# Layer 2's first edge pass: four buffers in place of two, bfloat16 marks, and indices staged for two groups

## The edit

Rows, marks and sums get four buffers in place of two, and so do the two PSUM tiles; the scan's own output keeps two. Marks come from the bfloat16 table `same16` in two transfers of 64 partitions, in place of one transfer from the float32 table `same`. ScalarE copies the indices of two groups and both halves in one instruction, once in two groups, after both groups that used the slot have landed. TensorE transposes the loaded rows before it waits for the gathered ones. The loops take four groups per turn, with the first four and the last ones outside, and the block in which GpSimd sets all semaphores to one goes; waits that only hold from the fourth group on are left out before it.

```diff
-    start_at_one(c, S.values())
-    S.update({f"gathered{s}": c.soft_sem(f"l2_gathered{s}") for s in range(2)})
+    S.update({f"gathered{s}": c.soft_sem(f"l2_gathered{s}") for s in range(4)})
...
-        idx = two("idx", [P, T, 2], I32)
-        q, vr = (two(n, [P, T, 2, D]) for n in ("q", "vr"))
-        fm, a, u = (two(n, [P, UE]) for n in ("fm", "a", "u"))
+        idx = many(2, "idx", [P, 2, 2 * T], I32)
+        q = many(4, "q", [P, T, 2 * D])
+        vr = many(4, "vr", [P, T, 2 * D])
+        marks = many(4, "marks", [P, UE], BF16)
+        a, u = many(2, "a", [P, UE]), many(4, "u", [P, UE])
...
         @block.sync
-                    sp.wait_ge(S["t_up"], g + 1)
-                    waited(sp, S["sync_waited"])
-                    sp.dma_start(vr[s][:, :, :, :].rearrange("p k h d -> p (k h d)"), group_rows(c.src_rows, g))\
-                        .then_inc(S[f"rows_in{s}"], 16)
-                    sp.wait_ge(S["filled"], g + 1)
-                    waited(sp, S["sync_waited"])
-                    sp.dma_start(fm[s][:, :], spread_marks(c.same, g)).then_inc(S[f"fm_in{s}"], 16)
+                if g.late(4):
+                    sp.wait_ge(S["t_up"], g.n - 3)
+                sp.dma_start(vr[g.s][:, :, :].rearrange("p k d -> p (k d)"), group_rows(c.src_rows, g.n))\
+                    .then_inc(S[f"rows_in{g.s}"], 16)
+                if g.late(4):
+                    sp.wait_ge(S["filled"], g.n - 3)
+                half_marks(sp, marks[g.s], c.same16, g, S[f"marks_in{g.s}"])
...
         @block.gpsimd
-                    pool.wait_ge(S["staged"], g + 2)
-                    pool.wait_ge(S["t_up"], g + 1)
-                    waited(pool, S["pool_waited"])
-                    for h in range(2):
-                        for k in range(T):
-                            nc.gpsimd.indirect_dma_start(
-                                q[s][:, k, h, :], None, c.node_rows,
-                                bass.IndirectOffsetOnAxis(idx[s][:, k, h:h + 1], 0)).then_inc(S[f"gathered{s}"], 16)
+                pool.wait_ge(S["staged"], g.q2 + 1)
+                if g.late(4):
+                    pool.wait_ge(S["t_up"], g.n - 3)
+                waited(pool, S["pool_waited"])
+                for h in range(2):
+                    for k in range(T):
+                        nc.gpsimd.indirect_dma_start(
+                            q[g.s][:, k, h * D:(h + 1) * D], None, c.node_rows,
+                            bass.IndirectOffsetOnAxis(idx[g.s // 2][:, h, g.s2 * T + k:g.s2 * T + k + 1], 0))\
+                            .then_inc(S[f"gathered{g.s}"], 16)
...
         @block.tensor
+                pe.wait_ge(S[f"rows_in{g.s}"], 16 * (g.q + 1))
+                if g.late(4):
+                    pe.wait_ge(S["added"], g.n - 3)
+                for k in range(T):
+                    t.transpose(by_tile(vt[g.s][:, :])[:, k, :], vr[g.s][:, k, :], c.ident[:, :])
+                pe.wait_ge(S[f"gathered{g.s}"], 128 * (g.q + 1))
+                for k in range(T):
+                    mm = t.transpose(by_tile(qt[g.s][:, :])[:, k, :], q[g.s][:, k, :], c.ident[:, :])
+                mm.then_inc(S["t_up"], 1)
...
         @block.scalar
+            def stage(m, slot):
+                nc.scalar.copy(idx[slot][:, :, :], c.dsti[:, 0:UNITS * T].rearrange("p (h c) -> p h c", h=2)
+                               [:, :, bass.ds(m * 2 * T, 2 * T)]).then_inc(S["staged"], 1)
+
+            def restage(g):
+
+                if g.s2:
+                    act.wait_ge(S[f"gathered{g.s - 1}"], 128 * (g.q + 1))
+                    act.wait_ge(S[f"gathered{g.s}"], 128 * (g.q + 1))
+                    stage(g.q2 + 2, g.s // 2)
...
         @block.vector
+                v.tensor_tensor_scan(a[g.s2][:, :], marks[g.s][:, :], vt[g.s][:, :], a[1 - g.s2][:, UE - 1:UE],
+                                     ALU.mult, ALU.add).then_inc(S["filled"], 1)
```

More of the change, by code:

```diff
@@ L867, in _ @@
                     .then_inc(done, 1)
-def spread_marks(table, g):
-    return table[0:EP, :].rearrange("(h e) o -> h (e o)", h=2)[:, bass.ds(g * UE, UE)].unsqueeze(1)\
-        .to_broadcast([2, 64, UE])
 def group_rows(table, g):
@@ L1443, in layer2_first, with many @@
     nc = c.nc
-    names = ("pool_waited", "sync_waited", "staged",
-             "t_up", "filled", "added", "rows_in0", "rows_in1", "fm_in0",
-             "fm_in1", "stored0", "stored1")
+    names = ("pool_waited", "staged", "t_up", "filled", "added", "begun",
+             "rows_in0", "rows_in1", "rows_in2", "rows_in3", "marks_in0", "marks_in1", "marks_in2", "marks_in3",
+             "stored0", "stored1", "stored2", "stored3")
     S = {n: c.sem("l2_" + n) for n in names}
-    start_at_one(c, S.values())
-    S.update({f"gathered{s}": c.soft_sem(f"l2_gathered{s}") for s in range(2)})
-    LOOPS = (HU - 4) // 2
+    S.update({f"gathered{s}": c.soft_sem(f"l2_gathered{s}") for s in range(4)})
     with ExitStack() as local:
[L1452 to L1456, removed]
-        idx = two("idx", [P, T, 2], I32)
-        q, vr = (two(n, [P, T, 2, D]) for n in ("q", "vr"))
-        fm, a, u = (two(n, [P, UE]) for n in ("fm", "a", "u"))
-        qt, vt = ([local.enter_context(nc.psum_tensor(f"l2_{n}{s}", [P, UE], F32)) for s in range(2)]
+        def many(n, name, shape, dt=F32):
+            return [local.enter_context(nc.sbuf_tensor(f"l2_{name}{s}", shape, dt)) for s in range(n)]
+        idx = many(2, "idx", [P, 2, 2 * T], I32)
[3 more added lines that the diff above has]
+        a, u = many(2, "a", [P, UE]), many(4, "u", [P, UE])
+        qt, vt = ([local.enter_context(nc.psum_tensor(f"l2_{n}{s}", [P, UE], F32)) for s in range(4)]
                   for n in ("qt", "vt"))
@@ L1469, in _, with body @@
         def _(sp):
-            with sp.Fori(0, HU // 2) as i:
-                for s in range(2):
-                    g = 2 * i + s
-                    sp.wait_ge(S["t_up"], g + 1)
-                    waited(sp, S["sync_waited"])
-                    sp.dma_start(vr[s][:, :, :, :].rearrange("p k h d -> p (k h d)"), group_rows(c.src_rows, g))\
-                        .then_inc(S[f"rows_in{s}"], 16)
-                    sp.wait_ge(S["filled"], g + 1)
-                    waited(sp, S["sync_waited"])
-                    sp.dma_start(fm[s][:, :], spread_marks(c.same, g)).then_inc(S[f"fm_in{s}"], 16)
+            def body(g):
+                if g.late(4):
[5 more added lines that the diff above has]
+                half_marks(sp, marks[g.s], c.same16, g, S[f"marks_in{g.s}"])
@@ L1481, in _, with body @@
+            for n in range(4):
+                body(quad(n))
+            quads(sp, body, 4, HU)
         @block.gpsimd
         def _(pool):
-            with pool.Fori(0, HU // 2) as i:
-                for s in range(2):
-                    g = 2 * i + s
-                    pool.wait_ge(S["staged"], g + 2)
-                    pool.wait_ge(S["t_up"], g + 1)
-                    waited(pool, S["pool_waited"])
-                    for h in range(2):
-                        for k in range(T):
-                            nc.gpsimd.indirect_dma_start(
-                                q[s][:, k, h, :], None, c.node_rows,
-                                bass.IndirectOffsetOnAxis(idx[s][:, k, h:h + 1], 0)).then_inc(S[f"gathered{s}"], 16)
+            def body(g):
+                pool.wait_ge(S["staged"], g.q2 + 1)
[8 more added lines that the diff above has]
+                            .then_inc(S[f"gathered{g.s}"], 16)
@@ L1495, in _ @@
+            for n in range(4):
+                body(quad(n))
+            quads(pool, body, 4, HU)
         @block.tensor
         def _(pe):
[L1497 to L1507, removed]
+            t = nc.tensor
@@ new lines, in turn @@
+            def turn(g):
+                pe.wait_ge(S[f"rows_in{g.s}"], 16 * (g.q + 1))
[7 more added lines that the diff above has]
+                mm.then_inc(S["t_up"], 1)
@@ L1509, in _ @@
+            quads(pe, turn, 0, HU)
         @block.scalar
         def _(act):
[L1511 to L1514, removed]
+            def stage(m, slot):
+                nc.scalar.copy(idx[slot][:, :, :], c.dsti[:, 0:UNITS * T].rearrange("p (h c) -> p h c", h=2)
+                               [:, :, bass.ds(m * 2 * T, 2 * T)]).then_inc(S["staged"], 1)
@@ L1516, in give @@
+            def restage(g):
[3 more added lines that the diff above has]
+                    stage(g.q2 + 2, g.s // 2)
             def give(g):
-                act.wait_ge(S["added"], g.n + 3)
+                act.wait_ge(S["added"], g.n + 1)
                 act.dma_start(c.u_dram[bass.ds(g.n * P, P), :], u[g.s][:, :]).then_inc(S[f"stored{g.s}"], 16)
-            zero = Turn(0, 0)
@@ L1521, in _ @@
[L1521 to L1530, removed]
-                give(g)
[L1533 to L1536, removed]
@@ L1537, in _, with body @@
-            for s in range(2):
-                act.wait_ge(S[f"stored{s}"], 16 * (HU // 2) + 1)
+            stage(0, 0)
+            stage(1, 1)
```

(24 more changed lines are left out.)

## The program it belongs to

```python
xi = x[edge_row]
xj = x[edge_col]
feat = jnp.concatenate([xi, xj - xi], axis=1)
h = jax.nn.relu(_bn(feat @ W1 + b1, g1, be1))
h = jax.nn.relu(_bn(h @ W2 + b2, g2, be2))
out = jax.ops.segment_max(h, edge_row, num_segments=x.shape[0])
```

## The kernel as it stood

| what | us |
|---|---|
| time, median of 3 runs (13925.21 to 13928.99) | 13925.66 |
| the profiled execution's own time | 13880.71 |
| its span | 13878.7 |
| GpSimd busy in the span | 9308.0 (67%) |
| TensorE busy | 7331.7 (53%) |
| VectorE busy | 6271.9 (45%) |
| ScalarE busy | 2433.4 (18%) |
| gathers of layer 2's first pass, from the first start to the last | 8643.1 to 10728.9 |

### One profiled run, no edit

How to read it: one execution, slowest core, us unless ns; L and a number is a source line. 1 busy time by engine, 2 the same in 40 slices (tenths; PEclk the granted TensorE clock), 3 DMA queues, 4 the chain that set the end, 5 groups by cost and what they waited for, 6 DMA issues and landing times. The chain is left out here.

```text
span 13878.7 us, 173280 instructions
## 1 busy us (share of the span) xinstructions
PE 7331.7 (53%) x38142; PEld 6026.1 (43%) x38142; DVE 6271.9 (45%) x18525; ACT 2433.4 (18%) x6921; POOL 9308.0 (67%) x8457
## 2 busy tenths in 40 slices
PE   3655555555555555236666644111111737888885
PEld 2444444444444444236666632111111425555553
DVE  5744444444444444235555542222222844555563
ACT  0011111111111111011111110000000513444442
POOL 0288888888888888457777752777776026777774
PEclk9999999999999999855555555555555968999998
DMA  1133333333333333243333321444444925666663
GB/s 57 23 57 59 57 59 57 59 57 59 57 59 57 59 57 59 31 110 100 100 100 100 98 75 50 102 101 101 102 101 95 302 94 152 177 175 177 180 185 98
DMA packets 1534368, 1317.40 MB, mean 95 GB/s; under 512 B 916579, under 2 KB 1085240, under 8 KB 1531906
## 3 DMA queue, kind: packets, MB, share of 16 engines
q1 hardware_dynamic: 937682, 754.87, 19.2%
q0 software_dynamic: 451200, 297.17, 16.7%
q10 hardware_dynamic: 145440, 264.83, 5.2%
HBM read 789.19 MB, written 526.79 MB: 95 GB/s over the span
## 5 line engine op out<-in xcount | busy, mean ns | idle before, releaser
L655 POOL DMA_INDIRECT agg_part<-sums,row x1616 | 2533.4, 1568 | 1078.0 <-ACT rec L502 586.1
L547 PE MATMUL picks<-hist_now,pick 104*128 104x64 f32 x3232 | 1091.0, 441 | 1996.1 <-ACT hist_now L507 1977.2
L1936 POOL DMA_INDIRECT l_q<-node_wide,l_idx x1616 | 1679.8, 1039 | 548.5 <-issue 459.0
L1009 POOL DMA_INDIRECT l_q<-normed_rows,l_idx x1616 | 1645.1, 1018 | 575.8 <-issue 492.2
L1491 POOL DMA_INDIRECT l_q<-node_rows,l_idx x1616 | 1524.7, 944 | 579.6 <-issue 535.2
L658 POOL DMA_INDIRECT records<-rec,place x1616 | 1576.6, 976 | 492.6 <-issue 492.6
L547 PEld LDWEIGHTS picks<-hist_now,pick 104*128 104x128 f32 x3232 | 829.0, 317 | 2182.7 <-ACT hist_now L507 2163.6
L1505 PE MATMUL l_qt<-ident,l_q 128*128 128x128 f32 x808 | 224.4, 433 | 1771.6 <-DMA l_q<-node_rows,l_idx 1771.6
L614 DVE CUSTOM_DVE_ANT_0 junk<-picks,shot_lo 128x64 f32<-128x64 f32 x1616 | 266.1, 221 | 1562.9 <-PE picks L547 1562.9
L1505 PEld LDWEIGHTS l_qt<-ident,l_q 128*128 128x128 f32 x808 | 144.5, 217 | 1851.3 <-issue 1851.3
L1551 DVE TENSOR_TENSOR_SCAN l_a<-l_fm,l_a,l_vt 128x512 f32<-128x512 f32 x202 | 258.5, 1280 | 1510.1 <-PE l_vt L1505 1510.1
(11 more groups left out here) (345 smaller groups left out, 17723.6 us busy)
## 6 DMA issues: line engine op xcount, KB each, us to landing
src_wide<-row_zeros SPq DMA_DIRECT2D x404, 256.0 KB
l_vr<-src_rows SPq DMA_DIRECT2D x404, 256.0 KB, 3.3
l_vr<-src_wide SPq DMA_DIRECT2D x404, 256.0 KB
seg_wide<-l_ob ACTq DMA_DIRECT2D x404, 256.0 KB, 2.1
src_rows<-row_zeros SPq DMA_DIRECT2D x404, 128.0 KB
l_marks<-same_as_before SPq DMA_DIRECT2D x404, 128.0 KB, 3.1
seg_rows<-l_ob ACTq DMA_DIRECT2D x202, 256.0 KB, 2.1
l_fm<-same_as_before SPq DMA_DIRECT2D x202, 256.0 KB
```

Of the source, the lines that this page charges most:

```text
L547: t.matmul(picks[:, k * LO:(k + 1) * LO], pick[s][:, k * P:(k + 1) * P], table[k % 2][:, :], start=True, stop=True).then_inc(S["picked"], 1)
L655: nc.gpsimd.indirect_dma_start(c.agg_parts[n], bass.IndirectOffsetOnAxis(row[s][:, k:k + 1], 0), sums[s][:, k, :], None, compute_op=ALU.ad ...
L1009: nc.gpsimd.indirect_dma_start(q[g.s][:, k, h * (D + 1):(h + 1) * (D + 1)], None, c.normed_rows[h], bass.IndirectOffsetOnAxis(idx[g.s // 2 ...
L1936: nc.gpsimd.indirect_dma_start(q[g.s][:, k, :], None, c.node_wide, bass.IndirectOffsetOnAxis(idx[g.s // 2][:, g.s2 * T + k:g.s2 * T + k + ...
```

## A guess before measuring

The prediction took GpSimd's gathers to bound layer 2's first pass, with a floor of 2014 us. From 13925.7 us it took 72 for the long gaps and 3 for head and tail: 13851 us, range 13838 to 13929.

## Measured

New time over old: 0.9943, so faster.

| what | before | after |
|---|---|---|
| median of 6 runs, us | 13927.33 (13925.16 to 13935.3) | 13849.72 (13811.64 to 13869.59) |
| ratio after / before | | 0.9943, interval 0.9929 to 0.9956 |
| span of the profiled execution, us | 13878.7 | 13844.6 |
| gathers of the pass, first start to last start, us | 2085.8 | 2015.9 |

A forecast was written before the change was run, and what follows sets the result against it.

The forecast's parts named there:

- What bounds the pass: Layer 2's first pass: bound by GpSimd's 1616 gathers, 1.25 us each, a floor of 2014 us for about 2090.
- Buffers take nothing off the path by themselves: Layer 2's first pass: more buffers for rows, marks and sums, or halved mark bytes, gain nothing, as other engines await gathers.
- The long gaps go, 72 us: Layer 2's first pass: 14 gaps, one about every 112 gathers, some 5.1 us above the usual, vanish: -72 us.
- The reason given for it: Layer 0's edge pass, with four slots and indices staged for two groups, has no such gap over 0.3 us.
- The rival, that the long gaps belong to the gather queue and stay,: Layer 2's first pass: the long gaps remain and the time is 13922 us; within 0.2% was given 0.30.
- bfloat16 marks that stretch the gathers: Layer 2's first pass: GpSimd's instruction stretches 95 ns under VectorE's scans, 154 us slower, 14004 us; slower was given 0.06.
- Head and tail, 3 us: Layer 2's first pass: earlier transposes of the last group save 0.9 us, dropping the semaphore-setting block some 2 us.
- The sum: Whole kernel: 13925.7 - 72 - 3 = 13851 us; faster by over 0.2% was given 0.64.

## Afterwards

### Why the prediction was right, and where its reasons missed

- **The main cause.** The time fell because the gathers of the pass count on four completion semaphores (the counters that a gather raises when its rows have landed) in place of two. With two, GpSimd stopped after gather 113 and then once per 112 gathers until the group just issued had landed: 14 stops, with 3.7 to 6.0 us between two gathers where 0.30 is usual. With only the semaphores raised to four in the kernel before, the gathers took 2016.4 us in place of 2085.8, and the kernel 0.9952 of its time (0.9936 to 0.9968). With two put back into a kernel with four buffers, the 14 stops were back and the gathers took 2076.8 us, where the same kernel with four took 2016.3. At all 14 stops of every kernel with two, GpSimd went on 1.80 us after the semaphore's last count for that group.
- **What the other parts gave.** The marks moved in two even transfers, as the only change to the kernel before, left the 14 stops in place and shortened them to 2.0 to 2.1 us. The gathers then took 2041.2 us, 44.6 less, and the kernel 0.9965 of its time (0.9953 to 0.9978). With four semaphores this adds nothing, as there is no stop left to shorten. The whole kernel gained 78 us and the pass 69.9. The interval of the ratio, 0.9929 to 0.9956, spans 61 to 99 us, so nothing beyond the pass is shown by it.
- **What bounds the pass** was read rightly: gathers of 944 ns at a distance of 1.25 us, a floor of 2014 us. The kernel after needs 2015.9 us from the first start to the last.
- **Buffers take nothing off the path by themselves** was right. With two slots and four semaphores the pass is as short as with four slots.
- **The long gaps go, 72 us.** They went, and the pass is 69.9 us shorter (2085.8 - 2015.9). Their number (14), their distance (112 gathers) and their size (5.1 us above the usual gap forecast, 5.0 measured) had been read well.
- **The reason given for it failed.** The prediction inferred it from likeness: layer 0's pass has no long gap, and has four slots and indices staged for two groups, so these were held to remove them. A kernel with two slots and one group staged at a time has none either, once it has four completion semaphores. Layer 0's pass has four of those as well, and so has layer 3's; of three things that the two passes had in common, the prediction named the two that don't matter.
- **The rival, that the long gaps belong to the gather queue and stay,** was half right. They do belong to it, as they stand in the middle of a group, where the program waits for nothing. But the queue's wait depends on how the kernel counts its gathers, and the change altered that by the way.
- **bfloat16 marks that stretch the gathers** didn't come: the longest gather took 972 ns before and after. The marks' number format and their bytes were worth nothing here: with four semaphores, float32 marks in the one old transfer gave 2016.3 us too.
- **Head and tail, 3 us.** The block that sets the semaphores to one was forecast at 2 us and gave about 1: GpSimd sat idle for 17.6 us before its first gather in the kernel before and for 16.7 in the kernel after. It was 17.6 to 18.1 us in the three kernels with the block and 16.5 to 16.7 in the six without it, which also copy their first indices in fewer instructions; the two are not told apart. The first gather starts 3.1 us earlier in the kernel after, but that shows little, as this start lies anywhere from 8639.9 to 8652.8 us over the nine traces. At the tail, the scan of the last group starts 1.2 us after its transposes begin (10660.96 to 10662.12) in place of 2.0 (10734.53 to 10736.54), 0.85 for the forecast 0.9. Together that is about 2 us for the forecast 3.
- **The sum** was 13851 us and the median is 13849.72. That closeness is partly luck, as the long gaps went for another reason than the one given. The kernel's runs lie between 13811.64 and 13869.59 us, and in the two profiled executions the final perceptron alone differs by some 40 us with the clock granted to TensorE (0.82 and 0.52).

### What to carry to other kernels

A gap for which the profile shows no releaser, and that comes back after the same number of gathers, in the middle of a group, is not a wait written in the program; count the instructions between two such gaps, and look at what resumes just before each ends. Where GpSimd issues long runs of indirect DMAs, let them count on four completion semaphores rather than two; here that needed no more buffers. Where two must do, even transfers beside the gathers shortened the stops. When another pass of the same kernel lacks a fault, list everything in which it differs before crediting the difference that was meant.

### What the runs showed of the hardware that was not expected

- **The length of the stop follows the landing time.** With two semaphores and the marks on two engines it was 5.3 to 6.0 us at twelve of 14 places in the kernel before, and 4.3 to 4.9 in the kernel with four buffers. With the marks spread over all engines it was 2.0 to 2.1 us at the same 14 places. In the kernel after, spreading changed nothing measurable in the pass (2015.9 us, and 2016.3 with the old marks), as no gather was held back for a landing there.
- **The busy time of a gather is not its transfer.** The Trainium skill, page "Perfetto Trace Analysis", section "DMA Instruction — SWDGE (GPSIMD)", says that its end in the profile is the writing of the last descriptor. The trace agrees: the instruction takes 0.94 us and its rows land about 2.5 us after issue in the kernel after. It fits with this that the stop appears as idle time before the next gather and not as a longer one.
- **A transfer can look whole and use two engines.** A source with a broadcast axis behind an outer axis of two kept exactly two packets of its queue under way for 46% of the pass. The median store of the sums took 5.9 us to land in that kernel, 3.1 us in the same kernel with only the marks spread over all engines, and 2.8 us in the kernel after.
